# One sequence at a time, four banks each: 128x128 products on block diagonals in a linear attention stage

## The diff under test

One sequence after another.

Sequences go through one by one in place of pairs, two of them in flight, each with a PSUM tile of four banks. The four 32x32 products of a chunk become one 128x128 product whose stationary side is a block diagonal: `k_diag`, `v_diag` and `z_diag` are zeroed once, and for every sequence four DMAs each copy the quads of k, v and the sums onto the diagonal (`place`), chunk index innermost, so that a stationary column is read with a stride of 16 elements. The part of the earlier chunks is accumulated into the same banks as the part inside a chunk. One scan with a factor of 0 at each start replaces the doubling steps; one `pick` of four instructions on 512 elements replaces four stages of 128. The layernorm's scaling goes to ScalarE, the output bias to GpSimd, the gathers read the slots without a copy, and all loops are unrolled. The diff, cut to its core:

```diff
+        k_by_place = sb2("k_by_place", [P, C, NCH])
-        kv = sb2("kv1", [P, 2, NCH, C])
+        kv = sb2("kv1", [P, 2, C, NCH])
-        score = [sb2(f"score{k}", [P, QUARTER, SUB, C]) for k in range(2)]
-        sums = [sb2(f"zsum{k}", [P, NCH, C]) for k in range(2)]
+        k_diag = sb2("k_diag", [P, QD, C, NCH])
+        v_diag = sb2("v_diag", [P, QD, C, NCH])
+        z_diag = sb2("z_diag", [P, QD, C, NCH])
+        score = sb2("score", [P, NCH, SUB, C])
+        sums = sb2("zsum", [P, C, NCH])
...
-        bank = [[ctx.enter_context(nc.psum_tensor(f"bank{k}_{b}", [P, 512], F32)) for b in range(2)] for k in range(4)]
+        bank = [ctx.enter_context(nc.psum_tensor(f"bank_{b}", [P, 4, 512], F32)) for b in range(2)]
...
+            def place(n, signal, dst, src, placed):
+                sp.wait_ge(signal, START + n + 1)
+                for q in range(QD):
+                    sp.dma_start(dst[n % 2][quad(q), q], src[quad(q)]).then_inc(placed[n % 2], 16)
...
+            for n in range(-1, N):
+                b, o = n % 2, 1 - n % 2
+                if n >= 0:
+                    place(n, sums_ready, z_diag, sums[b], z_placed)
+                if n >= 1:
+                    store_x3(n - 1)
+                if n + 1 < N:
+                    place(n + 1, k_laid, k_diag, k_by_place[o], k_placed)
+                    place(n + 1, v_turned, v_diag, kv[o][:, 1], v_placed)
+                if n + 2 < N:
+                    store_xn(n + 2)
+                if n + 4 < N:
+                    load(n + 4)
...
+                        at = keep["slot"][:, n * TILES + t, 2 + k:3 + k]
+                        pool.indirect_dma_start(
+                            out=got[k][n % 2][:, t, :], out_offset=None, in_=dram["rows0"][:, :],
+                            in_offset=bass.IndirectOffsetOnAxis(ap=at, axis=0),
+                            bounds_check=G0 * GS - 1, oob_is_err=False).then_inc(gathered[n % 2], 16)
...
+            def add_bias(n):
+                nc.gpsimd.tensor_tensor(x2[n % 3][:], x_new[n % 2][:],
+                                        b_out[:].unsqueeze(1).to_broadcast([P, TILES, D]), ALU.add
+                                        ).then_inc(x2_ready, 1)
...
+            for n in range(-1, N):
+                if n + 3 < N:
+                    gather(n + 3)
+                if n + 2 < N:
+                    root(n + 2)
+                    add_bias(n + 2)
...
+                for t in range(TILES):
+                    ins = nc.scalar.activation(xn[b][:, t], x_new[b][:, t], ACT.Identity, bias=shift[b][:, t:t + 1],
+                                               scale=rstd[b][:, t:t + 1])
+                ins.then_inc(xn_ready, 1)
...
+                if n >= 2:
+                    act.wait_ge(k_placed[b], START + PLACED * (n // 2))
+                nc.scalar.activation(k_by_place[b][:].rearrange("p d c -> p c d"),
+                                     bank[b][:, 1].rearrange("p (c d) -> p c d", d=C), ACT.Identity,
+                                     bias=b_qkv[:, 1:2]).then_inc(k_laid, 1)
+                keep_part(n, 2, 0, 0, q_kept)
+                act.wait_ge(q_kept, START + n + 1)
+                for s in range(SUB):
...
+                dve.wait_ge(rstd_ready, START + n + 1)
+                Ve.scalar_tensor_tensor(out=shift[b][:], in0=moments[b][:, :, 0], scalar=-1.0, in1=rstd[b][:],
+                                        op0=ALU.mult, op1=ALU.mult).then_inc(shift_ready, 1)
+            def tokens_first(n):
+                b = n % 2
+                dve.wait_ge(v_kept, START + n + 1)
+                if n >= 2:
+                    dve.wait_ge(v_placed[b], START + PLACED * (n // 2))
+                for j, turned in ((1, v_turned), (0, k_turned)):
+                    Ve.transpose(kv[b][:, j].rearrange("p d c -> p c d"), qkv[b][:, 1 + j]).then_inc(turned, 1)
...
+            def add_up(n):
+                b = n % 2
+                dve.wait_ge(kv_made, START + n + 1)
+                if n >= 2:
+                    dve.wait_ge(z_placed[b], START + PLACED * (n // 2))
+                Ve.tensor_tensor_scan(sums[b][:].rearrange("p d c -> p (d c)"), inside[:].rearrange("p d c -> p (d c)"),
+                                      bank[b][:, 3], 0.0, ALU.mult, ALU.add).then_inc(sums_ready, 1)
+            def keep_scores(n, h):
+                b = n % 2
+                dve.wait_ge(scores_made, START + 4 * n + 2 * h + 2)
+                Ve.tensor_tensor(score[b][:, HALF * h:HALF * (h + 1)].rearrange("p c s d -> p (c s) d"),
+                                 bank[b][:, 2 * h:2 * h + 2].rearrange("p k (c d) -> p (k c) d", d=C),
+                                 masks[:, 1:2, :].to_broadcast([P, HALF * SUB, C]), ALU.mult
+                                 ).then_inc(scores_kept, 1)
...
+            def pick(n):
+                b = n % 2
+                made = bank[b][:].rearrange("p k (c s d) -> p (k c) s d", s=SUB, d=C)
+                dve.wait_ge(ctx_made, START + n + 1)
+                own.link(Ve.tensor_scalar(ctxT[b][:], made[:, :, 0], subs[:, 0:1], None, ALU.mult))
                 for s in range(1, SUB):
+                    own.link(Ve.scalar_tensor_tensor(out=ctxT[b][:], in0=made[:, :, s], scalar=subs[:, s:s + 1],
+                                                     in1=ctxT[b][:], op0=ALU.mult, op1=ALU.add))
+                dve.sem_inc(picked, 1)
+                Ve.tensor_tensor(ctxT[b][:], ctxT[b][:], norm[b][:], ALU.mult).then_inc(ctx_ready, 1)
...
+            for n in range(-1, N + 1):
+                if n >= 1:
+                    pick(n - 1)
+                if 0 <= n < N:
+                    add_up(n)
+                    keep_scores(n, 0)
+                if n >= 1:
+                    add_x2(n - 1)
+                if 0 <= n < N:
+                    keep_scores(n, 1)
+                if n + 2 < N:
+                    combine(n + 2)
+                if n + 1 < N:
+                    tokens_first(n + 1)
+                    keep_logits(n + 1)
+                if n + 2 < N:
+                    shifts(n + 2)
...
+            def states(n):
+                b = n % 2
+                pe.wait_ge(k_turned, START + n + 1)
+                for u in range(NCH):
+                    for q in range(QD):
+                        ins = mm(bank[b][quad(q), 3].rearrange("p (d c) -> p d c", c=NCH)[:, :, u], kv[b][quad(q), 0, :, u], kv[b][quad(q), 1, :, u],
+                                 start=True, stop=True)
+                ins.then_inc(kv_made, 1)
+            def scores(n, g):
+                b = n % 2
+                for u in range(GROUP * g, GROUP * (g + 1)):
+                    ins = mm(bank[b][:, g, bass.ts(u % GROUP, P)], k_diag[b][:].rearrange("p q d c -> p (q d) c")[:, :, u],
+                             q_sub[b][:, u].rearrange("p s d -> p (s d)"), start=True, stop=True)
+                ins.then_inc(scores_made, 1)
+            def context(n):
+                b = n % 2
+                pe.wait_ge(v_placed[b], START + PLACED * (n // 2 + 1))
+                for h in range(2):
+                    pe.wait_ge(scores_kept, START + 2 * n + h + 1)
+                    for u in range(HALF * h, HALF * (h + 1)):
+                        mm(bank[b][:, u // GROUP, bass.ts(u % GROUP, P)], v_diag[b][:].rearrange("p q d c -> p (q d) c")[:, :, u],
+                           score[b][:, u].rearrange("p s d -> p (s d)"), start=u % GROUP == 0, stop=True,
+                           skip_group_check=True)
+                pe.wait_ge(z_placed[b], START + PLACED * (n // 2 + 1))
+                for u in range(1, NCH):
+                    ins = mm(bank[b][:, u // GROUP, bass.ts(u % GROUP, P)], z_diag[b][:].rearrange("p q d c -> p (q d) c")[:, :, u - 1],
+                             q_sub[b][:, u].rearrange("p s d -> p (s d)"), start=False, stop=True,
+                             skip_group_check=True)
+                ins.then_inc(ctx_made, 1)
...
+            for n in range(-1, N):
+                b = n % 2
+                if n >= 0:
+                    states(n)
+                    pe.wait_ge(k_placed[b], START + PLACED * (n // 2 + 1))
+                    pe.wait_ge(q_ready, START + n + 1)
+                    scores(n, 0)
+                    pe.wait_ge(logits_kept, START + n + 1)
+                    scores(n, 1)
+                    pe.wait_ge(norm_ready, START + n + 1)
+                    scores(n, 2)
+                if n + 1 < N:
+                    transposes(n + 1)
+                if n >= 1:
+                    output(n - 1)
+                if n >= 0:
+                    pe.wait_ge(sums_ready, START + n + 1)
+                    scores(n, 3)
+                if n + 1 < N:
+                    project(n + 1)
+                if n >= 0:
+                    context(n)
+            output(N - 1)
```

More of the change, by code:

```diff
@@ L2073, in phase_linear @@
     W = C // SUB
-    QUARTER = NCH // 4
+    GROUP = NCH // 4
+    HALF = 2 * GROUP
     with ExitStack() as ctx:
```

(265 more changed lines are left out.)

126 lines of the change are left out of this document (31 added, 95 removed).

## What the kernel has to compute

```python
xn = _layernorm(x)                         # x: the output of layer 0, (16, 512, 128)
qk = xn @ Wqk + bqk
v = xn @ Wv + bv
n = xn @ Wn + bn
scores = einsum('bthd,bshd->bhts', q, k)
mask = tril(ones((s, s)))
attn = scores * mask / exp(transpose(n))[:, :, :, None]
ctx = einsum('bhts,bshd->bthd', attn, v).reshape(b, s, 128)
x = x + ctx @ Wo + bo + experts(xn)
```

## The kernel as it stood

| what | value |
|---|---|
| time, median of 3 runs | 2109.31 us (2105.55 to 2110.87) |
| the profiled execution: time, span | 2126.88 us, 2125.2 us |
| mean granted TensorE clock | 0.84 |
| busy share of the span: PE, DVE, ACT, POOL | 73%, 58%, 35%, 32% |
| `phase_linear`: first 32x32 product, last one | 1420 us, 1845 us |

### One profiled run, no edit

One profiled execution on the slowest core, in us unless ns is written; L12 is line 12 of the kernel. 1 busy time (PEld: TensorE's weight loads), 2 busy tenths in 40 slices (PEclk: granted clock), 3 DMA queues, 4 the chain that ended last, 5 costly groups with the idle time before them and its releaser, 6 DMA issues. The chain is left out here.

```text
span 2125.2 us, 62584 instructions
## 1 busy us (share of the span) xinstructions
PE 1555.1 (73%) x25598; PEld 1208.8 (57%) x25598; DVE 1239.1 (58%) x2619; ACT 737.2 (35%) x1202; POOL 683.6 (32%) x651
## 2 busy tenths in 40 slices
PE   6667469578777787783299999747777777549785
PEld 2333224277776777782267777535556566448675
DVE  5877553244677786777544444346767777664332
ACT  3666412255444544452233333222221211032221
POOL 2001000154546654652200000153333330007776
PEclk8888779788879887886599999867878878879998
DMA  5343320123233234323144444321111111007664
GB/s 177 121 158 148 126 75 0 45 65 94 79 89 107 60 102 111 87 66 79 45 140 145 140 140 144 101 56 52 52 37 52 52 47 32 24 25 210 189 188 116
DMA packets 275841, 200.49 MB, mean 94 GB/s; under 512 B 89355, under 2 KB 243980, under 8 KB 272160
## 3 DMA queue, kind: packets, MB, share of 16 engines
q1 hardware_dynamic: 259584, 155.14, 25.1%
q0 software_dynamic: 16032, 41.98, 6.4%
HBM read 117.35 MB, written 68.16 MB: 87 GB/s over the span
## 5 line engine op out<-in xcount | busy, mean ns | idle before, releaser
L1233 PE MATMUL psA<-arows,pair_p 64*64 64x64 f32 (+1 forms) x5120 | 206.3, 245 | 27.5 <-ACT arows L888 12.2
L1233 PEld LDWEIGHTS psA<-arows,pair_p 64*64 64x64 f32 x5120 | 196.4, 162 | 38.8 <-issue 36.2
L2491 PE MATMUL bank<-score,kv 32*32 32x128 f32 x2048 | 126.0, 324 | 67.2 <-DVEq L2366 64.8
L1711 ACT ACTIVATE relu_l<-psEH_l 128x512 f32<-128x512 f32 x160 | 95.5, 597 | 180.3 <-PE psEH_l L1779 180.3
L1736 DVE TENSOR_TENSOR ehid_l<-relu_l 128x512 f32<-128x512 f32 x160 | 110.8, 693 | 69.8 <-ACT relu_l L1711 67.7
L1790 PE MATMUL psY_l<-w_down_l,ehid_l 128*128 128x128 f32 x1280 | 149.3, 275 | 0.0
L2214 POOL DMA_INDIRECT got<-scratch_rows,index x128 | 130.8, 1022 | 54.6 <-issue 38.1
L1779 PE MATMUL psEH_l<-rowsT_l,w_up_l 128*128 128x512 f32 x320 | 146.6, 601 | 1.7 <-ACT rowsT_l L1700 1.7
L1790 PEld LDWEIGHTS psY_l<-w_down_l,ehid_l 128*128 128x128 f32 x1280 | 146.1, 192 | 0.5 <-issue 0.5
L877 ACT ACTIVATE pair_p<-powT,side 128x512 f32<-128x512 f32 x160 | 106.6, 714 | 110.2 <-DVE powT L1039 89.4
L818 POOL DMA_INDIRECT scratch_slots<-xnr,slot x128 | 125.0, 976 | 37.0 <-issue 36.1
(11 more groups left out here) (262 smaller groups left out, 3533.2 us busy)
## 6 DMA issues: line engine op xcount, KB each, us to landing
scratch_head<-head SPq DMA_DIRECT2D x16, 1024.0 KB, 3.9
head_t<-scratch_head SPq DMA_DIRECT2D x16, 768.0 KB
scratch_slots<-zeros POOLq DMA_DIRECT2D x10, 1024.0 KB, 5.6
rows_l<-scratch_slots SPq DMA_DIRECT2D x40, 256.0 KB, 3.0
w_up_l<-in_w_fc SPq DMA_DIRECT2D x40, 256.0 KB, 2.7
w_down_l<-in_w_down SPq DMA_DIRECT2D x40, 256.0 KB, 3.0
scratch_rows<-outs_l SPq DMA_DIRECT2D x40, 256.0 KB, 2.9
w_up_x<-in_w_fc SPq DMA_DIRECT2D x40, 256.0 KB
```

The lines of the kernel that those rows point to most:

```text
L1233: ins = mm(psA[b][half(s), u, part], left[half(s), u].rearrange("p k d -> p (k d)"), right[half(s), u, part], start=True, stop=True)
L1711: nc.scalar.activation(relu[b][:, m], psH[:, m], ACT.Relu).then_inc(relu_ready[b], 1)
L2491: ins = mm(bank[2][b][quad(q), bass.ts(u % QUARTER, P)], kv[b][quad(q), 1, u], score[j % 2][b][quad(q), u % QUARTER].rearrange("p s d -> p ...
```

## A guess before measuring

The prediction took a ring of handovers from pick to pick, beside VectorE's 13 us, to pace the stage at 15.5 us a sequence. Saving 11.5 us, times 16, gave 184 us and about 1928 us, range 1890 to 1985.

## Timing with the edit

Change in run time: +1.4%.

| what | before | after |
|---|---|---|
| time, median of 4 runs | 2110.09 us (2105.55 to 2117.33) | 2139.39 us (2136.43 to 2142.03) |
| ratio to before | 1 | 1.0135, 95% interval 1.0103 to 1.0167 |
| the profiled execution: time, span | 2126.88, 2125.2 us | 2136.43, 2134.7 us |
| mean granted TensorE clock | 0.84 | 0.881 |
| the stage in the trace, from its predecessor's last VectorE copy to the next phase's first GpSimd fill | 1366.1 to 1854.9: 488.8 us | 1358.2 to 1864.0: 505.8 us |

The change made the kernel slower, by 29 us or 1.35% in the medians, where 182 us less was forecast. That is little, but clear of the noise: the slowest run of the kernel before on record took 2129.05 us, the fastest of the kernel after 2136.43. In the traces the stage itself grew by 17 us; the phases behind it take 270 to 271 us in both.

The account below looks back on a forecast made before the run.

Parts of the forecast that it names:

- What the change takes from the other engines: In the stage, per sequence: VectorE falls from 19.6 us to about 13, and GpSimd comes to about 13 too.
- The start one by one: At the stage's start, sequences entering singly behind the gathers were claimed to give little back; no size was stated.
- TensorE at 9.5 us a sequence: TensorE's work in the stage: 128x128 products 6.4 us, projections 2, state products 1, more where the clock falls.
- a ring of handovers: From one pick through output, last scores, projection and context to the next pick; paces the stage at 15.5 us a sequence.
- The price of 0.117 us: Cost of one 128x128 product on TensorE, from 149.3/1280; 47 block-diagonal and 8 plain products make 6.4 us.
- The strided read as a mild form: Strided stationary columns load at half speed on TensorE: 5 us a sequence, about 2010 us at worst; no chance of its own.
- that two sequences don't overlap: Sequences in flight run one after another: 31.5 us a sequence, 72 us lost, 2181 us; any slower end had chance 0.04.
- The 184 us forecast: Total saving in the stage: 11.5 us a sequence, times 16, leading to about 1928 us.
- The clock, kept near 0.83: TensorE's granted clock was assumed near 0.83 in the new stage, within the 15.5 us a sequence.

## Looking back

### Why the prediction was wrong

Forecast was 1928 us, measured 2139.39, slower than before. The main cause: TensorE reads the stationary columns of the block diagonals 64 bytes apart, which nearly doubles the time of each of these products, and since the change leaves TensorE as the engine that is never idle, all of that is time. With contiguous columns and nothing else changed the kernel took 1981.96 us, 157 us less.

- *What the change takes from the other engines: right.* VectorE was put at about 13 us a sequence; in the 28.69 us that one sequence now takes it is busy 14.2. Part of the difference is a reading: the copies and the mask of the old doubling sums were put at as much as the sums' 35.8 us and are 25.3 (lines L2341, 14.4, and L2332, 10.9, of the kernel before), so less was saved. GpSimd, put at about 13 too, is busy 10.7 us besides 2.4 of issue time between its gathers. The copies onto the diagonals gave no trouble: TensorE waited 1.0 us in all for a diagonal. The start one by one, which was to give little back, gave 13 us: the first 32x32 product comes 41 us into the stage (1358.2 to 1399.3) where it came 54 us in (1366.1 to 1420.2). So the sequences themselves lost 30 us and the stage 17.
- *TensorE at 9.5 us a sequence: the step that failed.* The prediction let a ring of handovers and VectorE set the pace, at 15.5 us a sequence, with TensorE well below it. TensorE's own work is 28.69 us, from the second sequence to the last it never waits, and it alone sets the pace. 10.0 us of the gap is the step of 16 elements: a sequence has 94 records of block-diagonal products in the trace, at 0.221 us each in place of 0.114. The other 9.2 us lead to the 18.69 us a sequence measured with contiguous columns, and most of these come from a reading error. The price of 0.117 us was worked out as busy time by record count, but a float32 product leaves two records, so a 128x128 product costs 0.23 us. The 47 block-diagonal products, four of the output and four transposes (one record each) come to 12.1 us with contiguous columns, not 6.4. The projections are 3.7 us for 2, the state products 2 for 1, and the router's products, 0.9, were left out.
- *The strided read as a mild form, "5 us a sequence and about 2010 us at worst": right mechanism, wrong size and wrong weight.* A record takes 1.9 times as long, its load 1.6 times (311 ns for 192), but the 5 us came from the halved price; 10 us were due. It stood outside the range instead of in the middle of it.
- *The way named for a slower end, that two sequences don't overlap: didn't happen.* They overlap so well that TensorE has no gap. The loss came from TensorE's own work. The 184 us forecast (2109 less 184 is 1925; the prediction writes 1928) would have been 133 with TensorE at 18.69 us, by (27.0 − 18.69) × 16. The kernel with contiguous columns took 132 us less than the kernel before in the runs beside it; its stage was 142 us shorter, 13 of these at the start and 129 in the sequences.
- *What the block diagonal was worth was not asked.* In the trace before, four chunks' 32x32 products with 128 columns and then 15 chunks' 32x32 products with the earlier sums look like this:

```profile
1630.57 1.08 PE L2491 MATMUL bank<-score,kv 32*32 32x128 f32 x32
1631.46 1.75 PE L2500 MATMUL bank<-qkv,zsum 32*32 32x32 f32 x120
1633.22 1.07 PE L2491 MATMUL bank<-score,kv 32*32 32x128 f32 x32
```

  At a granted clock of 1.00 the first 32 records went out in 0.89 us, 0.22 us for the four quads of a chunk; one 128x128 product with contiguous columns takes 0.23. Four small tiles side by side were as fast as the large one, so it bought TensorE nothing. The products with the earlier chunks' sums got dearer even so: 15 chunks with 32 moving columns had taken 1.76 us, 15 with 128 take 3.44 us contiguous and 6.65 us strided. TensorE gained by having no gaps to wait in, not by the shape of its products.
- *The clock, kept near 0.83: a gain that was not counted.* In the kernel before the granted clock swings within a turn between its two levels, and the four quads of a chunk take 0.43 us at 0.50 (1604.9 to 1608.6 us) where they take 0.22 at 1.00 (1610.4 to 1611.6); between such stretches TensorE stops, for up to 4.0 us, to wait for emptied banks. In the kernel after, where it never stops, 0.97 to 1.00 is granted. So the loss came in spite of the clock.

Of the 29 us between the medians the stage explains 17, in the traces; the rest is not settled, as executions of the unchanged kernel lay between 2105 and 2129 us.

### What to carry to other kernels

Lay a float32 stationary operand so that its columns are contiguous, or at most 8 bytes apart, and let the copies carry the awkward order: turning the layout here, with the chunk outermost so that every stationary column lies beside the next and means what it should, cost 98,000 more small packets, for which TensorE waited 3.1 us in all, and gave 1970.89 us. Before pricing a product from a trace, divide the number of its records by the number of products that the program issues. When a change fills one engine, price that engine's work first and to the instruction: a doubled price on an engine with slack is nothing, on the one that never idles it is the result.

### What the runs showed of the hardware

Stationary operands of float32 on TensorE, from start to start of the 32 records of one sequence; the steps of 2 and 4 are from one run each:

| step between stationary columns | time of a 128x128 float32 record | load |
|---|---|---|
| 1 element, 4 bytes | 0.114 us | 192 ns |
| 2 elements, 8 bytes | 0.120 us | 196 ns |
| 4 elements, 16 bytes | 0.236 us | 329 ns |
| 16 elements, 64 bytes | 0.221 us | 311 ns |

Not expected was that 16 bytes are dearer than 64; why stays open. VectorE's transposes pay for writing with a step of 64 bytes too (1.03 us for 0.67 contiguous), and so does ScalarE's copy of k (1.13 us for 0.68). The first is off the path; the second holds TensorE's router products a little, which begin 1.11 us after the projection ahead of them where it is 0.86 us once the layout is turned and k is written contiguously. A VectorE operation on 4 columns took about 1.0 to 1.2 us in all 16 sequences, where another with two operands of 8 columns takes 0.17 (L1525). Each time it ran beside GpSimd's bias add, and ended with it:

```profile
1616.98 1.29 POOL L2253 TENSOR_TENSOR x2s<-x2new,b_out 128x512 f32<-128x512 f32 x1
1617.21 0.18 DVE L2362 COPY logits<-bank 128x32 f32<-128x32 f32 x1
1617.27 1.02 DVE L2348 SCALAR_TENSOR_TENSOR shift<-moments,rstd 128x4 f32<-128x4 f32 x1
```

These are lines of the timeline after. That the two share something is inferred from the common end; no run took them apart.
